# Layer 1's copy of k stored behind the rows of maxima, turns one step later; layer 0's rows loaded behind the projections, four places for normalized tiles

**Profile.** The page is one execution under the profiler, slowest core; times in us unless marked ns, Lnnn a source line. Parts: engine busy times, 40 slices in busy tenths (PEclk is TensorE's granted clock), DMA queues, the critical chain, the costliest instruction groups (busy, mean ns, idle before and its releaser), DMA issues.

```text
span 2011.5 us, 31811 instructions
## 1 busy us (share of the span) xinstructions
PE 1807.4 (90%) x10745; PEld 880.9 (44%) x10745; DVE 1258.2 (63%) x3788; ACT 1025.9 (51%) x2064; POOL 337.4 (17%) x525
## 2 busy tenths in 40 slices
PE   4768999999899999998789898899999999999987
PEld 2213555555245444441234344444445454544444
DVE  6675555565645444457553776677776767676773
ACT  1444566555555555555554354455454545455454
POOL 2322221121012112113443111001010101011000
PEclk8878999999999999998999999999999999999998
DMA  6655432444744442342105244435454544555330
GB/s 156 186 138 118 79 74 68 80 80 82 205 77 64 69 64 53 53 58 77 50 22 79 41 66 65 71 62 78 75 81 65 71 70 68 83 73 69 63 49 22
DMA packets 144656, 155.82 MB, mean 77 GB/s; under 512 B 24696, under 2 KB 131472, under 8 KB 144496
## 3 DMA queue, kind: packets, MB, share of 16 engines
q1 hardware_dynamic: 123584, 114.71, 35.0%
q0 software_dynamic: 9024, 14.42, 4.1%
q10 hardware_dynamic: 11888, 24.64, 3.7%
HBM read 55.93 MB, written 33.69 MB: 45 GB/s over the span
## 4 chain that ended last, share of the span: by engine, by line
PE 61%; DVE 14%; DMA 10%; SPq 6%; issue 4%; ACT 3%; POOL 2%; ACTq 0%; DVEq 0%; POOLq 0%
PE p_PV L1129 11%; PE p_S L1112 8%; SPq L2298 6%; DMA t_R<-t_msp 5%; PE p_S L1056 5%; PE p_Ma L1332 4%; PE p_S L1073 4%; PE p_S L1189 4%; PE p_Ma L1212 4%; DVE p_S L1500 3%; PE p_Ma L1355 2%; DVE t_mx L1486 2%; PE p_S L1116 1%; DMA t_xTb<-xTd 1%; PE p_S L1212 1%
## 5 line engine op out<-in xcount | busy, mean ns | idle before, releaser
L1960 ACT ACTIVATE t_R<-p_S 128x512 f32<-128x512 f32 (+1 forms) x1216 | 683.3, 578 | 603.4 <-PE p_S L1116 422.0
L1500 DVE CUSTOM_DVE_ANT_0 p_S<-p_S,t_NM 128x128 f32<-128x128 f32 x1008 | 476.8, 514 | 223.6 <-PE p_S L1073 216.5
L1112 PE MATMUL p_S<-t_R 99*128 99x512 bf16 (+3 forms) x1536 | 478.0, 335 | 45.0 <-DMA t_R<-t_msp 24.0
L1486 DVE TENSOR_REDUCE t_mx<-p_S 128x1 f32<-128x512 f32 x512 | 347.1, 686 | 253.9 <-PE p_S L1056 252.6
L1129 PE MATMUL p_PV<-t_R 128*17 128x512 f32 (+3 forms) x3072 | 332.5, 506 | 1.5 <-ACT t_R L1960 1.0
L1073 PE MATMUL p_S<-t_R 96*128 96x128 bf16 x1008 | 255.9, 306 | 17.1 <-DMA t_R<-t_spl 9.4
L1112 PEld LDWEIGHTS p_S<-t_R 99*128 99x128 bf16 x1536 | 151.5, 99 | 177.6 <-issue 63.2
L1056 PE MATMUL p_S<-t_R 96*128 96x512 bf16 x512 | 203.2, 399 | 26.6 <-DVE t_mx L1486 16.8
L1116 PE MATMUL p_S<-t_NM 128*128 128x128 bf16 x1024 | 199.8, 221 | 0.0
L2162 POOL CAST t_spl<-t_rr 128x512 bf16<-128x512 f32 x80 | 49.2, 616 | 895.7 <-DVE t_rr L1458 895.7
L1073 PEld LDWEIGHTS p_S<-t_R 96*128 96x128 bf16 x1008 | 80.9, 98 | 185.5 <-DVE t_mx L1500 84.8
(11 more groups left out here) (282 smaller groups left out, 2162.0 us busy)
## 6 DMA issues: line engine op xcount, KB each, us to landing
t_R<-t_spl SPq DMA_DIRECT2D x480, 128.0 KB, 4.8
t_R<-in_w ACTq DMA_DIRECT2D x32, 512.0 KB, 7.1
t_R<-ks SPq DMA_DIRECT2D x96, 128.0 KB, 4.6
ks<-t_spl SPq DMA_DIRECT2D x16, 384.0 KB, 7.2
hTd<-t_NM SPq DMA_DIRECT2D x39, 128.0 KB, 2.5
ysd<-t_NM SPq DMA_DIRECT2D x39, 128.0 KB, 1.9
t_NM<-hTd SPq DMA_DIRECT2D x39, 128.0 KB, 2.2
ysd<-t_NM POOLq DMA_DIRECT2D x39, 128.0 KB, 3.1
```

Of the source, the lines that this page charges most:

```text
L1112: t = self.nc.tensor.matmul(bank[:, z, :], ka[0:99, h, kb * 128:(kb + 1) * 128], qa[0:99, h, n0:512], start=True, stop=not u.causal)
L1486: nc.vector.tensor_reduce(m.mx[:, g, 4 * j + qb:4 * j + qb + 1], m.S1[s1_bank(k)][:, :], AX.X, ALU.max).then_inc(s.s1_read, 1)
L1500: x = nc.vector.tensor_tensor_reduce(out=sc, in0=sc, in1=m.maskq[:, 512 - n:512], scale=1.0, scalar=NEG, op0=ALU.add, op1=ALU.max, accum_o ...
L1960: nc.scalar.activation(m.P1X[kb][j0 // per] if u.causal else m.P[p % 2][:, j0:j0 + per, :], m.s2_bank(k)[:, 0:per * n].rearrange("p (j n) ...
```

**Timings so far.**

- time, median of 3 runs: 2016.86 us (2015.64 to 2017.11)
- the profiled execution's own time, its span: 2013.77 us, 2011.5 us
- TensorE busy (matmul): 1807.4 us, 90% of the span
- VectorE, ScalarE, GpSimd busy: 1258.2, 1025.9, 337.4 us
- 0 to 940 us (layer 0): TensorE busy: 838.2 us
- 940 to 1180 us (low-rank net): TensorE busy: 201.7 us
- 1180 to 1950 us (layer 1's attentions): TensorE busy: 717.4 us, granted clock 0.98
- the chain that ended last: TensorE 61%, VectorE 14%, DMA 10%, SyncE's issues 6%
- DMA `ks<-t_spl`: 16 issues, 384 KB each, 7.2 us to landing
- DMA `t_R<-t_spl` (fans): 480 issues, 128 KB each, 4.8 us to landing
- DMA `t_NM<-hTd`: 39 issues, 128 KB each, 2.2 us to landing

**Reference program.**

```python
x = L0_attn_x
xn = layernorm(x)
x = x + softmax_attention(xn) + routed_ffn(xn)     # one of 8 experts per row, by argmax
xn = layernorm(x)

qkv = xn @ Wqkv_w.T + Wqkv_b                        # heads of 16
ctx = causal_attn(q, k, v)                          # softmax(q k / 4, masked) v
q2 = conv1d(ctx, conv_w, padding=1) + conv_b
ctx2 = causal_attn(q2, k, v)
out = ctx2 @ out_w.T + out_b
x = x + out + lowrank_ffn(xn)
```

**Patch.** In layer 1 the store of k's parts no longer follows the fans of k at once: it is issued in `values`, eleven steps later in the order of work. The transpose of a finished group of heads (`turn_o`) is issued one step later, and the steps of `fin1` are shifted by one. The convolution's matmuls wait for the half of the transposed context that each reads, not for both halves. In layer 0 the load of the next batch's transposed rows is issued at the end of the projections of the batch before, not at the start of its own. The second pass of the routed net has four places for its tiles, not two, and fetches four tiles ahead; the semaphores of the stores and of the fetches become one set.

```diff
@@ layer0
-          chain(e.affinities(0), e.turns(1), e.project_unit(u[1]), e.turns(2)),
+          chain(e.affinities(0), e.turns(1), e.project_unit(u[1]), e.arrive(1), e.turns(2)),
@@ Memory
-        self.hT = [NM[:, 512 + i * 256:768 + i * 256].rearrange("p (c n) -> p c n", c=2) for i in range(2)]
+        self.hT = [NM[:, i * 256:256 + i * 256].rearrange("p (c n) -> p c n", c=2) for i in (2, 3, 0, 1)]
@@ pre0
-        if u.c == 0:
-            self.load_x(u.b)
-            yield
         yield from self.project_unit(u)
+        yield
+        if u.c == 1 and u.b + 1 < NB:
+            self.load_x(u.b + 1)
         yield from steps(9)
+    def arrive(self, b):
+        self.load_x(b)
+        yield
@@ experts
         if p:
-            self.fetch(p, 0)
-            self.fetch(p, 1)
+            for t in range(4):
+                self.fetch(p, t)
-            ahead = t + 3 - p
+            ahead = t + 3 + p
@@ fin1
-        yield from steps(6)
+        yield from steps(7)
...
-        yield from steps(4)
+        yield from steps(3)
@@ TensorE.up
-                e.wait_ge(s.d_ht[t % 2], 16 * (t // 2 + 1))
+                e.wait_ge(s.d_ht[t % 4], fetched(t))
@@ TensorE.convolve
-            e.wait_ge(s.ct_done, 2 * b + 2)
...
+        e.wait_ge(s.ct_done, 2 * b + cc + 1)
@@ SyncE.fan
-        if u.kind == 1 and z == 1:
-            self.start(m.ks[2 * u.b + u.c], m.spl[:, 1, :, :], s.d_ks)
@@ SyncE.fetch
-        e.wait_ge(s.d_hts[t % 2], 16 * (t // 2 + 1))
-        e.wait_ge(s.up_mm, TM + max(t - 1, 0))
-        self.start(m.hT[t % 2], m.hTd[t], s.d_ht[t % 2])
+        e.wait_ge(s.d_ht[0], 16 * 20)
+        e.wait_ge(s.d_ht[1], 16 * 19)
+        e.wait_ge(s.up_mm, TM + max(t - 3, 0))
+        self.start(m.hT[t % 4], m.hTd[t], s.d_ht[t % 4])
@@ SyncE
+    def values(self, u):
+        self.e.wait_ge(self.s.lo_done, QK[u.n, 1])
+        self.start(self.m.ks[2 * u.b + u.c], self.m.spl[:, 1, :, :], self.s.d_ks)
```

More of the change, by code:

```diff
@@ L141, in bank_of, with fetched @@
     return 2 if u.n < 18 else (1, 0, 0)[z]
+def fetched(t):
+    return 16 * ((20, 19, 0, 0)[t % 4] + t // 4 + 1)
 def interleave(lanes):
@@ L509, in __init__ @@
         self.d_hs = [sem(f"d_hs{i}") for i in range(2)]
-        self.d_hts = [sem(f"d_hts{i}") for i in range(2)]
-        self.d_ht = [sem(f"d_ht{i}") for i in range(2)]
+        self.d_ht = [sem(f"d_ht{i}") for i in range(4)]
         self.hT_mm, self.hT_done = sem("hT_mm"), sem("hT_done")
@@ L1187, in up @@
             else:
-                e.wait_ge(s.d_ht[t % 2], 16 * (t // 2 + 1))
-        z = self.nc.tensor.matmul(m.MB[i][:, :], m.hT[t % 2][:, c, :],
+                e.wait_ge(s.d_ht[t % 4], fetched(t))
+        z = self.nc.tensor.matmul(m.MB[i][:, :], m.hT[t % (4 if p else 2)][:, c, :],
                                   m.W1[:, bass.ds(self.regs[t], 1), c, :], start=(c == 0), stop=(c == 1))
@@ L1745, in head @@
             e.wait_ge(s.up_mm, t - 1)
-            e.wait_ge(s.d_hts[t % 2], 16 * (t // 2))
+            e.wait_ge(s.d_ht[t % 2], 16 * (t // 2))
         for c in range(2):
@@ L2352, in head @@
         e.wait_ge(s.hT_done, t + 1)
-        self.start(m.hTd[t], m.hT[t % 2], s.d_hts[t % 2])
+        self.start(m.hTd[t], m.hT[t % 2], s.d_ht[t % 2])
     def fetch(self, p, t):
```

**Effect.** Faster: a run takes 2.4% less time than it did.

The changed kernel takes 1966.89 us (median, 1965.93 to 1971.31), the kernel before, run beside it, 2016.25 us (2015.55 to 2017.11). The ratio is 0.9759, with a 95% interval of 0.9742 to 0.9776: 49 us, or 2.4%, faster.

What follows compares the result with a forecast made beforehand. TensorE was taken to bound the kernel, busy for 1807.4 of 2011.5 us. Terms of 13, 8, 3, 5 and 2 us sum to 31, less 7 for waits taken over: 24 us less, 1993 us, range 1976 to 2010 us.

Steps and rivals of the forecast that it cites:

- the premise that a change here gives back only the idle time of TensorE's waits: Whole kernel: TensorE, busy for 1807.4 of 2011.5 us, bounds it; only idle time from its waits can be given back.
- 13 of 24.0 us of waits: Layer 1, scores' waits for the rows of maxima: storing k later saves 13 us, since VectorE follows closely.
- The step on how late the rows land: Layer 1's chain: rows land after 6.17 us behind k's store, 3.55 us without; the 2.6 us difference exceeds the longest wait.
- The deduction of 7 us: Taken off the 31 us sum for waits other engines take over, as VectorE and ScalarE hold TensorE up elsewhere.
- the transposes that come one step later: Transpose L1139 waits 8.0 us in 13 waits for a bank; a step more should save 5 us.
- the convolution's split waits: The convolution waits 5.8 us for the second half of its input; one matmul sooner saves 2 us.
- the terms of layer 1: Savings counted for k's later store (13 us), the later transposes (5 us) and the convolution's input (2 us).
- 8 of 11.5 us for the loaded rows: Layer 0's projections wait 7.0 + 4.5 us for rows, now asked for about a unit earlier; 8 us saved.
- 3 of 6.7 us for hTd: The second pass waits 6.7 us for hTd; four places should save 3 us.
- The other side that the prediction named: Layer 1: k's late store blocks ScalarE's next write, some 1.5 us in 16 units, 24 us; 2026 us, slower chance 0.08.

**Why the prediction was wrong.**

It forecast 24 us less (1993 us, 1976 to 2010); the kernel became 49 us faster, to 1966.89 us. The direction and the places were right. What failed is the premise that a change here gives back only the idle time of TensorE's waits, and with it the size of three terms. Of the span's 47.4 us, 35.0 are idle time and 12.4 are busy time of the same 10745 matmuls, at a mean granted clock of 0.966 in place of 0.961.

**The main cause is the store of k, and about half of what it cost was clock.** The prediction held that the 384 KB store of k, issued ahead of the rows of maxima that the scores need, makes these rows land late, and that moving it would save 13 of 24.0 us of waits. With that store moved alone the kernel took 1998.82 us, 20 us faster (ratio 0.9902); with it alone put back into the changed kernel it took 1997.64 us (0.9907, where the changed kernel has 0.9759), about 30 us slower. The wait itself was sized near: alone, the move took 9.9 us from the rows' waits in the stretch of layer 1 from unit 18 to unit 44 (a unit is the attention of one batch and eight heads; the stretch takes 714.2 us before). What the prediction lacked is that TensorE's clock falls after many of these waits. In that stretch TensorE's busy time fell by a further 8.5 us with the store moved alone, with the same matmuls, and the mean granted clock rose from 0.98 to 1.00. Putting the store back into the changed kernel cost 10.9 us of waits and 17.3 us of busy time there, at a clock of 0.96 in place of 0.99. In that kernel the clock fell beside each of the twelve waits for rows of 1.57 us and more; in the changed kernel it fell beside none of the twelve of 1.33 us and less.

The Trainium skill, "TensorE: Matmul & The Clock Gate", Part 1 (the HAM clock gate), says that TensorE's default is the throttled state of 1.2 GHz and that activity releases it. The trace agrees: 7 us in which a wait of 2.27 us ended ran at a mean clock of 0.76, and 7 us in which one of 1.33 us ended at 1.00.

**The step on how late the rows land was off.** The prediction took 2.6 us from two cases, 6.17 us with a store ahead and 3.55 us without. But the two differ in more than the store: in the second case only the six copies of one projection's parts stood just ahead of the rows on SyncE's queue, in the first twelve copies and the store. In the very unit of the 6.17 us, with the store moved alone, the rows landed after 5.42 us; in the same unit of the changed kernel they landed 6.67 us after their last issue with the store put back ahead of them and 5.73 us with it behind. So the store is worth 0.75 and 0.94 us there, not 2.6 us, and the rest of the delay stays without it. Twelve of the waits in the stretch are for rows with the store just ahead, and the 10.9 us that putting it back adds come to 0.9 us for each. The trace with the store moved alone points at the copies for the rest: its chain has twelve landings of rows behind twelve copies of 128 KB, after 4.39 to 5.77 us, and four behind six copies, after 3.08 to 4.10 us. The number of copies was not varied by itself. That the 13 us came near is luck in part: they were counted as a share of the waits, on the strength of a delay of 2.6 us that the store does not make.

The Trainium skill, "DMA: Bandwidth & Descriptors", section "Queues, rings and completion order", says that each DMA engine takes the descriptors of one issuing engine's row in the order of their ring. The trace agrees as far as it goes: the transfer issued ahead delays the one behind, by the 0.94 us.

**The deduction of 7 us, for waits that other engines would take over, was not due in the whole change.** The prediction counted the transposes that come one step later at 5 us and the convolution's split waits at 2 us, and took 7 us off the sum. With the store behind the rows, the two parts brought the stretch from 695.8 to 687.9 us, 7.9 us shorter, though the waits for the rows grew from 11.7 to 16.0 us. Without the store's move it is otherwise. With the later transposes alone, the stretch took 715.3 us, no less than before: the waits for the rows grew by 3.9 us and the busy time by 5.0 us. With both parts but the store ahead of the rows, it took 716.1 us, though 15.7 us of waits had gone. With the split waits alone the stretch was 5.7 us shorter, near the 5.8 us of their length. So waits are handed on, mostly to the wait for the rows, and the store's move is what lets the later transposes pay. The stretch as a whole lost 19.0 us of idle time, where the terms of layer 1 less the deduction come to 13 us.

**The two parts in layer 0 were right in kind and counted too small.** The prediction took 8 of 11.5 us for the loaded rows and 3 of 6.7 us for hTd, the tiles that the routed net fetches in its second pass, 11 us together. At the end of layer 0 the changed kernel is 23.0 us ahead, 15.4 of them idle time and 7.6 busy time; layer 0 ends at 936.0 to 939.9 us in four traces with neither part and at 914.4 and 916.8 us in two with both. The earlier load alone made the kernel 9 us faster (ratio 0.9955), the four places alone 8 us (0.9959). Both lines of waits went to nothing, not to a half. In units 11 to 13, where they meet, 10.0 us of waits vanished, and 4.4 us of busy time with them, as the clock rose from 0.98 to 1.00; with either part alone the clock stayed at 0.98. The two act together there: over units 11 to 14 the load alone saves 0.4 us, since the last wait for hTd only comes a unit later, the places alone 7.1 us and both 14.6 us.

The sum of the main parts, from the traces: 23.0 us in layer 0, 18.4 us for the store alone in layer 1's stretch, 7.9 us for the transposes and the convolution on top of it, less 1.9 us in the rest, make the span's 47.4 us. The other side that the prediction named, the late store holding up ScalarE's next write of k's parts, did not come: the store landed in 5.2 us where it took 7.2 us, and the waits that the trace lists for this write of ScalarE all end with TensorE's projections.

**What to carry to other kernels.**

Where TensorE is busy for 90% of the span, price a wait at its length and then look at the granted clock just behind it: here waits of about 2 us, followed by a lower clock, cost about twice their length, and shortening them by under a microsecond brought back both. Look for the one wait in a repeated stretch that takes up what the other parts free, and change it first; a part tried singly behind it can look worthless, as the later transposes did, and pay once it is short. A small transfer that the next work needs goes ahead of a large one that nobody needs soon, on a queue that takes them in order.

**What was not expected of the hardware.**

The clock reacts to short waits, but not to each. In the kernel with the store put back, TensorE was busy for 677.71 of 716.10 us (95%), and yet its mean granted clock was 0.96, by falls beside the twelve waits of 1.57 to 2.94 us; in the changed kernel, with twelve of fourteen waits at 1.33 us or less, it was 0.99. In the layer 1 stretch of all eight traces, none of the 49 waits for rows between 0.3 and 1.4 us was followed by a fall, and 41 of the 67 longer ones were (within 2.5 us of the wait's end). In the kernel before, one of 1.54 us was followed by a fall and ones of 1.59 and 2.31 us were not; with the later transposes alone, one of 3.06 us was not. What decides among the longer waits stays open.
